# A perceiver block on eight cores: gather of the expert inputs reordered, gate constants loaded early, rows of maxima turned by fp32r products

## The chip, the cores and the metric

The kernel runs on all 8 cores of one Trainium2 chip. Four cores share one batch element; each of them computes the attention layers in full and one quarter of the output columns of the expert layer, so no core waits for another. The metric is the device time of the slowest core, in microseconds (us).

## What is computed

```python
def _L0_xattn_ref(q, k, v, mask, Wq, bq, Wk, bk, Wv, bv, Wo, bo):   # 16 heads of 32, 8192 keys
    qm, km, vm = heads(q @ Wq.T + bq), heads(k @ Wk.T + bk), heads(v @ Wv.T + bv)
    attn = softmax(where(mask, qm @ km.T / sqrt(32), -1e8))
    return merge(attn @ vm) @ Wo.T + bo

def _L0_attn_ref(x, Wq, Wk, Wv, Wo, bo):                            # 16 heads of 64, 512 keys
    return merge(softmax(q @ k.T * 64 ** -0.5) @ v) @ Wo + bo

def _L0_ffn_ref(x, gate_w, w_gate, w_up, w_down):                   # 8 experts, each takes 128 rows of 512
    affinity = transpose(softmax(x @ gate_w.T))
    gating, idx = top_k(affinity, 128)
    x_in = x[idx]
    h = silu(x_in @ w_gate.T) * (x_in @ w_up.T)
    return zeros_like(x).at[idx].add(gating[..., None] * (h @ w_down.T))

x = x + _L0_xattn_ref(layernorm(x), ctx, ctx, mask, ...)            # x: 2 x 512 x 512, ctx: 2 x 8192 x 512
x = x + _L0_attn_ref(layernorm(x), ...)
x = x + _L0_ffn_ref(layernorm(x), ...)
```

## The kernel before

All data is float32. Where a product must be as exact as float32 but cheap, an operand is split into a high part that float32r holds and a low part, and three fp32r products replace one fp32 product. Names that end in `_hi` and `_lo` are these parts. `g["ps"]` is the whole PSUM, 8 banks of 512 columns.

Each stage is a block with one hand-written program per engine. An engine runs its instructions in the order in which they are written, and the engines meet only at semaphores (`wait_ge`, `then_inc`). Nothing reorders the work but this text.

The stages in order of time:

- `project_context` forms keys (all 16 tiles of the context) and the queries, and stores them in DRAM.
- `cross_attention` first forms the values, then runs over 16 heads. For a head, `leading` computes products of high parts, from which VectorE takes the maximum of every query (`look`, L777), and `tensor_reduce` (L782) leaves them in `m["row"]`, one column for each block of 128 queries. `turn(n)` (L605 to L610) makes a row out of these columns: four TensorE products with the identity as moving operand and a 2-column stationary operand whose first column is ones. ScalarE's `take_row` copies the result into two rows of the query operand, so that the score product (L638) subtracts mask and maximum by itself. `values` (L654, L656) adds the weighted values.
- `output_projection`, `normalise_rows`, `self_projections`: dense products.
- `self_attention` runs over 16 heads of 64. `max_product` (L1137) computes the scores once for the maxima, `read_max` (L1286) reduces them into `m["mx"]`, `turn_maxima` (L1145) turns four columns into one row as above, `read_row` (L1291) copies it into the query operand; `scores` (L1158, L1159) and `values` (L1173) follow.
- `routed_experts`. Head: the rows are normalised and turned (`turn_rows`, L1448), `logit_strips` (L1458) and `logits` (L1464) give the gate's logits, a softmax follows, two transposes (L1535) bring the affinities into lists, and VectorE finds the 128 largest of each list in 16 rounds (L1684, L1687). Then flags, prefix sums (L1541 to L1545), and `m["sel"]` (L1707): for each of 4 blocks q of 128 rows and each of the 8x128 slots a 0 or 1. The gather is a product of rows with `sel`: 8 banks n (bank n holds feature block n % 4 of the experts' half n // 4), each the sum of 4 blocks q times the parts `row_hi` and `row_lo`, 64 products of 512 columns in all (L1557). `slots_of(q)` (L1469) multiplies `sel` with `aux` (index and gate value in parts): 32 products with a moving operand of 4 columns. Then 64 parts of expert weights pass: `hidden` (L1487), `turn` (L1497), `down` (L1506).

VectorE waits for `consts` at 48, that is for three transfers: `tok_col`, `tok_row` and `pick`, whose issue stands behind that of the first four weight transfers. TensorE waits for `landed` at 32 (`gw`, `gw_fold`) ahead of the first strip product.

## Time and profile before

| | us |
|---|---|
| median of 3 runs (lowest, highest) | 1829.64 (1814.91, 2058.35) |
| the profiled execution | 1816.52 |
| its span on the slowest core (first to last instruction) | 1814.7 |
| span of the eight cores | 1797.0 to 1814.7 |
| TensorE busy on that core | 1712.6 (94%) |
| weight loads / VectorE / ScalarE / GpSimd busy | 992.6 / 1146.4 / 971.4 / 794.2 |

The profiled execution is 1.8 us longer than its span; a time saved in the span is saved in the execution. In the rows, PE is TensorE's products, PEld its weight loads, DVE VectorE, ACT ScalarE, POOL GpSimd, SPq the queue that issues DMAs. A brace such as [0.78 <-DVE x] is idle time ahead of the instruction and what ended it. A product of fp32 operands is recorded as two instructions, one of fp32r operands as one; both operand types are printed as f32. `128*2 128x128` reads: stationary operand 128 partitions by 2 columns, moving operand 128 partitions by 128 columns.

### The profile page before, as it was taken

Reading aid. Unit: us, or ns where it says so; the run is one execution under the profiler, and the core shown is the slowest. Engines: PE = TensorE matmul, PEld = TensorE weight load, DVE = VectorE, ACT = ScalarE, POOL = GpSimd, SP = SyncE. Lnnn points to the kernel's source line nnn. Section 1 sums busy time; section 2 is a strip of 40 time slices with the busy share of each in tenths; the row PEclk is TensorE's granted clock in tenths of the full one; section 3 lists DMA queues with packets and bytes.
Section 4 is the critical chain, followed back from the end, with each engine's and each line's share of the span. In section 5 each row is a group of like instructions: output and inputs, shape, how many; then the busy total and the mean of one; then the engine's idle time right before and its main releaser. Section 6 shows DMA issues by size and latency. Waiting matters only on the chain. (4 is left out here: it accounts for less than half of the span.)

```text
span 1814.7 us, 24043 instructions; the slowest of 8 cores (1797.0 to 1814.7 us)
## 1 busy us (share of the span) xinstructions
PE 1712.6 (94%) x9075; PEld 992.6 (55%) x9075; DVE 1146.4 (63%) x1184; ACT 971.4 (54%) x1576; POOL 794.2 (44%) x353
## 2 busy tenths in 40 slices
PE   7999889999999999999999999999789996799999
PEld 5778677773333333333333333333576554688887
DVE  5866434545777777777777677742643775577776
ACT  3433233335666666666666666676333542266665
POOL 0100000005989998899998898995000111100000
PEclk9999999998999999999999999999799997799999
DMA  8899898659554355545435555330365314199994
GB/s 279 258 283 274 253 229 203 186 151 192 117 121 89 89 113 116 122 110 116 94 90 118 110 127 110 81 88 1 124 230 159 108 35 137 80 302 330 332 334 168
DMA packets 171239, 293.12 MB, mean 162 GB/s; under 512 B 14130, under 2 KB 92722, under 8 KB 157746
## 3 DMA queue, kind: packets, MB, share of 16 engines
q1 hardware_dynamic: 171124, 291.58, 58.4%
q8 instruction: 72, 1.18, 0.3%
q14 instruction: 43, 0.35, 0.1%
HBM read 230.37 MB, written 61.16 MB: 161 GB/s over the span
## 5 line engine op out<-in xcount | busy, mean ns | idle before, releaser
L777 DVE CUSTOM_DVE_ANT_0 ps<-ps,xa_bias 128x2048 f32<-128x2048 f32 x256 | 588.7, 2300 | 266.1 <-PE ps L595 266.1
L765 POOL TENSOR_TENSOR xa_sums<-xa_p,xa_sums 128x1024 f32<-128x1024 f32 x294 | 698.7, 2377 | 86.5 <-ACT xa_p L744 50.8
L744 ACT ACTIVATE xa_p<-ps 128x512 f32<-128x512 f32 x1024 | 543.6, 598 | 269.4 <-PE ps L638 266.6
L654 PE MATMUL ps<-xa_p,xa_v 128*32 128x512 f32 x2048 | 382.6, 620 | 0.0
L656 PE MATMUL ps<-xa_p,xa_ones 128*32 128x512 f32 x704 | 378.3, 620 | 0.0
L638 PE MATMUL ps<-xa_q,xa_k 98*128 98x512 f32 x1024 | 350.9, 442 | 1.0 <-ACT xa_q L714 0.7
L638 PEld LDWEIGHTS ps<-xa_q,xa_k 98*128 98x128 f32 x1024 | 169.9, 192 | 279.9 <-ACT xa_p L744 215.0
L765 POOL TENSOR_TENSOR xa_sums<-xa_p 128x1024 f32<-128x1024 f32 x16 | 38.1, 2380 | 360.9 <-ACT xa_p L744 360.1
L595 PE MATMUL ps<-xa_km,xa_qm 32*128 32x512 f32 x1024 | 131.1, 501 | 21.0 <-DVE xa_mx L777 21.0
L1626 DVE TENSOR_TENSOR ex_w_lo<-m_parts,ex_w_hi 128x2048 fp32r<-128x2048 f32 x62 | 141.5, 2283 | 0.0
L675 PE MATMUL ps<-w_wv_hi,xa_k 128*128 128x512 f32 x480 | 123.1, 399 | 12.9 <-DVE xa_k L794 12.9
L595 PEld LDWEIGHTS ps<-xa_km,xa_qm 32*128 32x128 f32 x1024 | 49.4, 183 | 148.3 <-DVE xa_mx L777 119.9
L1584 ACT CAST ex_w_hi<-m_parts 128x2048 fp32r<-128x2048 f32 x64 | 123.1, 1925 | 0.0
L654 PEld LDWEIGHTS ps<-xa_p,xa_v 128*32 128x32 f32 x2048 | 53.5, 109 | 113.7 <-issue 79.0
L675 PEld LDWEIGHTS ps<-w_wv_hi,xa_k 128*128 128x128 f32 x480 | 89.5, 190 | 36.6 <-DVE xa_k L794 13.8
L296 ACT CAST proj_khi<-proj_kfull 128x512 fp32r<-128x512 f32 x64 | 39.6, 622 | 114.0 <-DVE proj_kfull L384 114.0
L730 ACT COPY xa_p<-ps 128x512 f32<-128x512 f32 x60 | 34.8, 588 | 106.9 <-PE ps L675 106.7
L794 DVE TENSOR_TENSOR xa_k<-c_raw,xa_k 128x2048 fp32r<-128x2048 f32 x15 | 34.3, 2289 | 85.3 <-ACT xa_k L720 85.3
L222 PE MATMUL ps<-c_hi,w_wk_hi 128*128 128x512 f32 x256 | 72.6, 409 | 14.3 <-ACT c_hi L283 13.2
L1487 PE MATMUL ps<-ex_w_hi,rt_xin_hi 128*128 128x512 f32 x256 | 75.3, 416 | 1.0 <-DVE ex_w_lo L1626 1.0
L1487 PE MATMUL ps<-ex_w_hi,rt_xin_lo 128*128 128x512 f32 x256 | 70.4, 397 | 0.0
L1487 PE MATMUL ps<-ex_w_lo,rt_xin_hi 128*128 128x512 f32 x256 | 70.1, 396 | 0.0
(230 smaller groups left out, 2138.9 us busy)
## 6 DMA issues: line engine op xcount, KB each, us to landing
m_parts<-in_w_gate_up SPq DMA_DIRECT2D x64, 1024.0 KB, 6.2
xa_k<-scr_k SPq DMA_DIRECT2D x192, 256.0 KB
c_raw<-in_ctx SPq DMA_DIRECT2D x31, 1024.0 KB, 11.5
xa_km<-scr_k SPq DMA_DIRECT2D x64, 256.0 KB, 6.2
xa_v<-scr_v SPq DMA_DIRECT2D x32, 512.0 KB, 8.8
scr_k<-proj_khi SPq DMA_DIRECT2D x15, 1024.0 KB, 9.4
scr_k<-proj_klo SPq DMA_DIRECT2D x15, 1024.0 KB, 12.6
scr_v<-xa_p SPq DMA_DIRECT2D x15, 1024.0 KB, 7.4
```

The costliest lines, as they stand in the source:

```text
L222: last = nc.tensor.matmul(g["ps"][:, f, :], weights[:, k, f * P:(f + 1) * P], tile[:, j % 2, k, :], start=(i == 0 and k == 0), stop=(i == ...
L595: last = nc.tensor.matmul(g["ps"][:, R + r, :], m["qm"][rows, n % 2, qb * P:(qb + 1) * P], m["km"][rows, n % 2, c, :], start=True, stop=True)
L638: nc.tensor.matmul(slot_bank("score", n, tile), keys, m["q"][0:ROWS_K, n % 2, :], start=True, stop=True).then_inc(s["scored"], 1)
L654: nc.tensor.matmul(g["ps"][j * XD:(j + 1) * XD, O, :], m["v"][:, n % 2, tile, :], weights(n, tile), start=(group == 0), stop=(tile + 3 >= ...
L656: nc.tensor.matmul(g["ps"][3 * XD:4 * XD, O, :], m["ones"][:], weights(n, denominator_tile(group)), start=(group == 0), stop=(group == GRO ...
L675: last = nc.tensor.matmul(g["ps"][:, t, :], tile[:, j % 2, k, t * P:(t + 1) * P], weights[:, k, :], start=(n == 0), stop=(n == 3 * KT - 1))
L744: nc.scalar.activation(m["p"][:, pair % RING, tile % 2 * BANK:(tile % 2 + 1) * BANK], g["ps"][:, SCORES + slot_of["score", n, tile] % SBAN ...
L765: nc.gpsimd.tensor_tensor(mine, m["p"][:, pair % RING, :], mine if i > 1 else m["p"][:, (n * PAIRS + on_pool[n][0]) % RING, :], ALU.add).t ...
L777: nc.vector.tensor_tensor_reduce(out=products, in0=products, in1=m["bias"][:, c].rearrange("p r x -> p (r x)"), scale=1.0, scalar=-3.0e38, ...
L1487: last = nc.tensor.matmul(g["ps"][:, GU + n % 2, :], x[:, k, e, :], w[:, k * 2 * PART:(k + 1) * 2 * PART], start=(count == 0), stop=(count ...
L1584: nc.scalar.copy(m["w_hi"][:, n % HIGHS], slot(n)[:, 0:GATE_UP]).then_inc(s["hi"], 1)
L1626: nc.vector.tensor_tensor(m["w_lo"][:, n % 2], slot(n)[:, 0:GATE_UP], m["w_hi"][:, n % HIGHS].bitcast(F32), ALU.subtract).then_inc(s["lo"], 1)
```

## The change

It has four parts. (1) `turn` and `turn_maxima` use an fp32r identity (`m["unit"]`, one small copy by ScalarE) and a stationary operand of 128 columns in place of 2 or 1. The maxima stand in one of the 128 columns, the others hold ones or zeros that one memset writes. (2) Five small constants are loaded in the first stage, three of them (`gw`, `gw_fold`, `tok_col`) taken from the routing stage; `first_row` is a new copy of `tok_row`'s first 128 columns, from which `before` and `slot` are made ahead of the softmax. VectorE and ScalarE no longer wait for `consts` ahead of the top-k. (3) `turn_rows` run earlier in TensorE's order. (4) `sel` is made by halves of four experts; the gather runs q over four open banks; the 32 small products come in one piece behind bank 5; `residual_columns` moves ahead of them.

```diff
+            for name, data in (("fold", ins["fold"]), ("gw", ins["gate_w"]), ("gw_fold", ins["gate_fold"]), ("tok_col", ins["tok_col"]),
+                               ("first_row", ins["tok_row"][:, 0:P])):
+                sp.dma_start(g[name][:], data).then_inc(s["fold"], 16)
...
-                    last = nc.tensor.matmul(out[3 * XD:ROWS_K, qb * P:(qb + 1) * P], m["row"][:, qb, :], g["ident"][:], start=True, stop=True)
+                    last = nc.tensor.matmul(out[:, qb * P:(qb + 1) * P], m["row"][:, qb, :], m["unit"][:], start=True, stop=True)
...
-                    last = nc.tensor.matmul(out[SD:SD + 1, qb * P:(qb + 1) * P], m["mx"][:, n % 2, qb:qb + 1], g["ident"][:],
+                    last = nc.tensor.matmul(out[:, qb * P:(qb + 1) * P], m["mx"][:, n % 2, qb, :], m["unit"][:],
...
+            nc.vector.memset(words(m["mx"][:]), 0.0).then_inc(s["zeros"], 1)
...
-            sp.dma_start(m["gw"][:], ins["gate_w"]).then_inc(s["landed"], 16)
-            sp.dma_start(m["gw_fold"][:], ins["gate_fold"]).then_inc(s["landed"], 16)
-            sp.dma_start(m["tok_col"][:], ins["tok_col"]).then_inc(s["consts"], 16)
-            sp.dma_start(m["tok_row"][:], ins["tok_row"]).then_inc(s["consts"], 16)
             fetch_part(sp, ins, parts, landed, 0)
             fetch_part(sp, ins, parts, landed, 1)
+            sp.dma_start(m["tok_row"][:], ins["tok_row"]).then_inc(s["consts"], 16)
...
+            pe.wait_ge(s["row_lo"], ROWS)
+            for q in range(QB):
+                pe.wait_ge(s["sel"], q + 1)
+                for n in range(KT):
+                    gather(n, q)
+            pe.wait_ge(s["sel"], 2 * QB)
+            for n in range(KT, OUTS):
                 if n == SLOT:
                     pe.wait_ge(s["gates"], 2)
-                count = 0
                 for q in range(QB):
...
+                    gather(n, q)
+                if n == SLOT - 2:
+                    slots()
...
-            dve.wait_ge(s["consts"], 16 * 3)
-            nc.vector.tensor_scalar(m["before"][:], m["tok_row"][:, 0:P], m["tok_col"][:, 0:1], None, ALU.is_gt).then_inc(s["flags"], 1)
-            nc.vector.tensor_scalar(m["slot"][:], m["tok_row"][:, 0:CAP], AWAY, None, ALU.subtract).then_inc(s["place"], 1)
```

TensorE at the head of the routing stage, before (`m_parts` are the normalised rows, `rt_gw` the gate weights; of the two names behind the arrow the left is the moving operand, the right the stationary one):

```order
L1448 MATMUL ps<-all_ident,m_parts 128x128 x8
L1458 MATMUL ps<-m_parts,rt_gw 32x128 x4
L1448 MATMUL ps<-all_ident,m_parts 128x128 x4
L1458 MATMUL ps<-m_parts,rt_gw 32x128 x4
L1464 MATMUL ps<-rt_gw_fold,ex_at 128x8
L1448 MATMUL ps<-all_ident,m_parts 128x128 x4
L1458 MATMUL ps<-m_parts,rt_gw 32x128 x4
L1464 MATMUL ps<-rt_gw_fold,ex_at 128x8
```

The same place in the changed kernel:

```order
L1454 MATMUL ps<-all_ident,m_parts 128x128 x12
L1462 MATMUL ps<-m_parts,all_gw 32x128 x4
L1454 MATMUL ps<-all_ident,m_parts 128x128 x4
L1462 MATMUL ps<-m_parts,all_gw 32x128 x4
L1468 MATMUL ps<-all_gw_fold,ex_at 128x8
L1462 MATMUL ps<-m_parts,all_gw 32x128 x4
L1468 MATMUL ps<-all_gw_fold,ex_at 128x8
```

The third and the fourth block of rows are each turned one step earlier.

VectorE from the softmax to the gate values, before:

```order
L1675 TENSOR_TENSOR rt_lists<-rt_lists,rt_mx 128x4x8 [waits rt_prob]
L1677 TENSOR_SCALAR rt_before<-ex_tok_row,rt_tok_col 128x128 [waits ex_consts]
L1678 TENSOR_SCALAR rt_slot<-ex_tok_row 128x128
L1684 MAX rt_val<-ps 40x8 [waits rt_top,rt_affturned]
...
L1707 TENSOR_TENSOR rt_sel<-rt_taken,rt_slot 128x1024 [waits rt_place]
L1707 TENSOR_TENSOR rt_sel<-rt_taken,rt_slot 128x1024 x3
L1711 COPY rt_idx_col<-ps 128x8 [waits rt_slots]
```

And in the changed kernel:

```order
L1685 TENSOR_TENSOR rt_lists<-rt_lists,rt_mx 128x4x8 [waits rt_prob]
L1691 MAX rt_val<-ps 40x8 [waits rt_top,rt_affturned]
...
L1715 TENSOR_TENSOR rt_sel<-rt_taken,rt_slot 128x512 [waits rt_place]
L1715 TENSOR_TENSOR rt_sel<-rt_taken,rt_slot 128x512 x7
L1653 TENSOR_SCALAR ex_own<-all_x,ex_pick 128x512 [waits ex_consts]
L1656 SCALAR_TENSOR_TENSOR ex_own<-all_x,ex_pick,ex_own 128x512 [waits ex_picked] x3
L1731 TENSOR_TENSOR rt_xin_lo<-ps,rt_xin_hi 128x512 [waits rt_xhi] x6
L1723 COPY rt_idx_col<-ps 128x8 [waits rt_slots]
```

The wait for `consts` moved behind `sel`, and the reading of the gate values behind six of the eight low parts.

TensorE in the gather, before, with the first block of the sum over q:

```order
L1557 MATMUL ps<-rt_sel,rt_row_hi 128x512
L1557 MATMUL ps<-rt_sel,rt_row_lo 128x512
L1469 MATMUL ps<-rt_aux,rt_sel 128x4 x8
L1557 MATMUL ps<-rt_sel,rt_row_hi 128x512
L1557 MATMUL ps<-rt_sel,rt_row_lo 128x512
L1469 MATMUL ps<-rt_aux,rt_sel 128x4 x8
```

In the changed kernel 48 products of L1556 stand in a row ahead of the small ones, and 16 behind:

```order
L1556 MATMUL ps<-rt_sel,rt_row_hi 128x512
L1556 MATMUL ps<-rt_sel,rt_row_lo 128x512
L1475 MATMUL ps<-rt_aux,rt_sel 128x4 x32
L1556 MATMUL ps<-rt_sel,rt_row_hi 128x512
L1556 MATMUL ps<-rt_sel,rt_row_lo 128x512
```

The small products went from four pieces of 8 between pairs of large ones to one piece of 32.

## Rows read from the trace of the kernel before

**Rows 1.** Stretches of the span: busy time of each engine, granted clock, DMA share

```profile
core 7: us, PE busy (x) PEld busy (x) DVE busy (x) ACT busy (x) POOL busy (x), PEclk, DMA share, GB/s
415.00:1215.00 800.00, 781.21 (x4811) 291.35 (x4811) 567.57 (x517) 524.17 (x987) 723.13 (x311) 0.98 0.51 113
...
1360.00:1500.00 140.00, 139.65 (x549) 87.34 (x548) 85.72 (x108) 63.20 (x85) 15.53 (x12) 1.00 0.34 100
...
1520.00:1553.00 33.00, 9.76 (x67) 6.37 (x67) 21.52 (x73) 10.07 (x15) 14.62 (x9) 0.51 0.82 297
1553.00:1580.00 27.00, 26.53 (x102) 22.74 (x103) 11.79 (x18) 5.13 (x9) 0.00 (x0) 0.71 0.00 0
```

**Rows 2.** Groups by line and form: count, busy us and mean ns, idle before

```profile
L638 PEld LDWEIGHTS ps<-xa_q,xa_k 98*128 98x128 f32 x1024 | 169.9, 192 | 279.9 <-ACT xa_p L744 215.0 <-issue 50.5 <-ACT xa_q L714 1.0
...
L609 PE MATMUL ps<-all_ident,xa_row 128*2 128x128 f32 x128 | 16.6, 272 | 0.7 <-ACT xa_p L730 0.7
L1145 PE MATMUL ps<-all_ident,sa_mx 128*1 128x128 f32 x128 | 16.6, 272 | 0.0
...
L609 PEld LDWEIGHTS ps<-all_ident,xa_row 128*2 128x2 f32 x128 | 9.6, 84 | 7.2 <-issue 3.8 <-ACT xa_p L730 1.1
```

**Rows 3.** Timeline of one turn in the cross attention: start, duration, instruction

```profile
1209.91 1.04 PE L609 MATMUL ps<-all_ident,xa_row 128*2 128x128 f32 x8
...
1210.88 0.73 PE L638 MATMUL ps<-xa_q,xa_k 98*128 98x512 f32 x2
1210.98 0.58 ACT L714 CAST xa_q<-ps 2x512 fp32r<-2x512 f32 x1 [0.37 <-PE ps L609]
```

**Rows 4.** Timeline of the self attention: first maxima, and one turn of TensorE

```profile
1360.57 1.89 DVE L1286 TENSOR_REDUCE sa_mx<-ps 128x1 f32<-128x512 f32 x3 [5.84 <-PE ps L1137]
...
1431.30 0.40 PE L1159 MATMUL ps<-sa_q,sa_k 65*128 65x512 f32 x1
1431.63 1.03 PE L1145 MATMUL ps<-all_ident,sa_mx 128*1 128x128 f32 x8
1432.59 1.98 PE L1173 MATMUL ps<-sa_p,v_v 128*128 128x512 f32 x4
```

**Rows 5.** Timeline of the routing stage's head

```profile
1521.27 1.97 PE L1448 MATMUL ps<-all_ident,m_parts 128*128 128x128 f32 x8 [3.80 <-DVE m_parts L1656]
...
1524.01 0.66 PE L1458 MATMUL ps<-m_parts,rt_gw 128*32 128x128 f32 x8 [0.78 <-DMA rt_gw_fold<-in_gate_fold]
...
1529.40 1.08 PE L1464 MATMUL ps<-rt_gw_fold,ex_at 128*128 128x8 f32 x4
...
1531.99 0.61 PE L1535 MATMUL ps<-all_ident,rt_lists 128*40 128x128 f32 x2 [1.50 <-DVE rt_lists L1675]
...
1534.04 0.29 DVE L1677 TENSOR_SCALAR rt_before<-ex_tok_row,rt_tok_col 128x128 bf16<-128x128 f32 x1 [2.11 <-DMA ex_pick<-in_pick]
...
1534.38 0.42 DVE L1684 MAX8 rt_val<-ps 40x8 f32<-40x256 f32 x1
```

**Rows 6.** Timeline of the gather

```profile
1552.10 4.63 DVE L1707 TENSOR_TENSOR rt_sel<-rt_taken,rt_slot 128x1024 fp32r<-128x1024 f32 x4
...
1553.47 0.77 PE L1557 MATMUL ps<-rt_sel,rt_row_hi 128*128 128x512 f32 x1 [1.90 <-DVE rt_sel L1707]
...
1556.02 0.77 PE L1557 MATMUL ps<-rt_sel,rt_row_hi 128*128 128x512 f32 x1
...
1563.70 0.78 PE L1557 MATMUL ps<-rt_sel,rt_row_hi 128*128 128x512 f32 x1
...
1568.54 0.43 PE L1557 MATMUL ps<-rt_sel,rt_row_lo 128*128 128x512 f32 x1
...
1578.78 1.09 PE L1487 MATMUL ps<-ex_w_hi,rt_xin_hi 128*128 128x512 f32 x4
```

**Rows 7.** Chain that ended last: two 128-column products, expert stage

```profile
1588.86 0.22 PE ps L1497 x2
```

**Rows 8.** Chain that ended last: from the gather's end to the third part

```profile
1578.98 0.58 ACT rt_xin_hi L1609
...
1585.78 3.08 PE ps L1487 x12
```

More of the change, by code:

```diff
@@ L605, in turn @@
             def turn(n):
+                if n == 0:
+                    pe.wait_ge(s["unit"], 1)
                 pe.wait_ge(s["maxed"], n + 1)
@@ L722, in _ @@
             split_hi(0)
+            nc.scalar.copy(m["unit"][:], g["ident"][:]).then_inc(s["unit"], 1)
             for j in range(VF):
@@ L807, in _ @@
             split_lo(0)
-            nc.vector.memset(m["row"][:], 1.0)
+            nc.vector.memset(words(m["row"][:]), 1.0)
             nc.vector.memset(words(m["q"][3 * XD:ROWS_K]), 1.0)
@@ L1062, in self_attention @@
     with ExitStack() as ctx:
-        s = semaphores(nc, ctx, "sa", "early ones unit vprod vread scored p pv ring_in ring_out row kept inv o o_hi o_lo "
+        s = semaphores(nc, ctx, "sa", "early ones zeros eye unit vprod vread scored p pv ring_in ring_out row kept inv o o_hi o_lo "
                        "w_hi w_lo biased prod added stats in0 in1 in2 in3")
@@ L1255, in read_values @@
                                ).then_inc(s["vread"], 1)
+            nc.scalar.copy(m["unit"][:], g["ident"][:]).then_inc(s["eye"], 1)
             for n in range(QB):
@@ L1451, in logit_strips @@
             def logit_strips(t):
-                if t == 0:
-                    pe.wait_ge(s["landed"], 32)
                 pe.wait_ge(s["xt"], t + 1)
@@ L1463, in logits, with slots @@
                 pe.wait_ge(s["parts"], t + 1)
-                nc.tensor.matmul(g["ps"][:, SLOT, t * E:(t + 1) * E], strips[:, t * P:(t + 1) * P], m["gw_fold"][:],
+                nc.tensor.matmul(g["ps"][:, SLOT, t * E:(t + 1) * E], strips[:, t * P:(t + 1) * P], g["gw_fold"][:],
                                  start=True, stop=True).then_inc(s["logits"], 1)
-            def slots_of(q):
+            def slots():
+                pe.wait_ge(s["aux"], 2)
                 for e in range(E):
-                    last = nc.tensor.matmul(g["ps"][:, SLOT, e * 4:(e + 1) * 4], m["sel"][:, q, e * CAP:(e + 1) * CAP], m["aux"][:, q, e, :],
-                                            start=(q == 0 and e == 0), stop=(q == QB - 1 and e == E - 1))
+                    for q in range(QB):
+                        last = nc.tensor.matmul(g["ps"][:, SLOT, e * 4:(e + 1) * 4], m["sel"][:, q, e * CAP:(e + 1) * CAP], m["aux"][:, q, e, :],
+                                                start=(q == 0), stop=(q == QB - 1))
                 last.then_inc(s["slots"], 1)
@@ L1598, in _ @@
             nc.scalar.activation(m["p"][:], m["p"][:], ACT.Exp).then_inc(s["exped"], 1)
-            act.wait_ge(s["consts"], 16 * 3)
-            nc.scalar.copy(m["aux"][:, :, :, 0], m["tok_col"][:].unsqueeze(2).to_broadcast([P, ROWS, E])).then_inc(s["hi_aux"], 1)
+            nc.scalar.copy(m["aux"][:, :, :, 0], g["tok_col"][:].unsqueeze(2).to_broadcast([P, ROWS, E])).then_inc(s["hi_aux"], 1)
             act.wait_ge(s["aff"], 2)
@@ L1658, in _ @@
             nc.vector.memset(m["all"][:], 1.0).then_inc(s["flags"], 1)
+            nc.vector.tensor_scalar(m["before"][:], g["first_row"][:], g["tok_col"][:, 0:1], None, ALU.is_gt).then_inc(s["flags"], 1)
+            nc.vector.tensor_scalar(m["slot"][:], g["first_row"][:, 0:CAP], AWAY, None, ALU.subtract).then_inc(s["place"], 1)
             nc.vector.memset(m["lists"][:], NEG).then_inc(s["aff"], 1)
@@ L1705, in _, with gates @@
             dve.wait_ge(s["place"], 3)
-            for q in range(QB):
-                nc.vector.tensor_tensor(m["sel"][:, q, :].rearrange("p (e c) -> p e c", c=CAP), m["taken"][:, q, :].unsqueeze(2).to_broadcast([P, E, CAP]),
-                                        m["slot"][:].unsqueeze(1).to_broadcast([P, E, CAP]), ALU.is_equal).then_inc(s["sel"], 1)
-            dve.wait_ge(s["slots"], QB)
+            for half in (slice(0, E // 2), slice(E // 2, E)):
+                for q in range(QB):
+                    nc.vector.tensor_tensor(m["sel"][:, q, :].rearrange("p (e c) -> p e c", c=CAP)[:, half],
+                                            m["taken"][:, q, half].unsqueeze(2).to_broadcast([P, E // 2, CAP]),
+                                            m["slot"][:].unsqueeze(1).to_broadcast([P, E // 2, CAP]), ALU.is_equal).then_inc(s["sel"], 1)
+            dve.wait_ge(s["consts"], 16 * 2)
+            residual_columns()
+            def gates():
+                dve.wait_ge(s["slots"], 1)
+                nc.vector.tensor_copy(idx_col[:], found[:, 0]).then_inc(s["gates"], 1)
+                nc.vector.tensor_reduce(gate[:], found[:, 1:4].rearrange("p a e -> p e a"), AX_X, ALU.add).then_inc(s["gates"], 1)
             found = g["ps"][:, SLOT, 0:4 * E].rearrange("p (e a) -> p a e", a=4)
-            nc.vector.tensor_copy(idx_col[:], found[:, 0]).then_inc(s["gates"], 1)
-            nc.vector.tensor_reduce(gate[:], found[:, 1:4].rearrange("p a e -> p e a"), AX_X, ALU.add).then_inc(s["gates"], 1)
-            residual_columns()
             for n in range(OUTS):
+                if n == SLOT - 1:
+                    gates()
                 dve.wait_ge(s["xhi"], n + 1)
```

46 lines of the change are left out of this document (21 added, 25 removed).

## The prediction

> **What bounds the kernel now.** I read the stretches first. In the cross attention TensorE is busy 781 of 800 us and in the self attention 139.65 of 140 [rows 1]: every product taken out of its order there shortens the kernel, so long as no engine behind it becomes the bound. GpSimd is the nearest, 723 of 800. In the routing stage the picture is another: from 1520 to 1553 TensorE works 9.8 of 33 us and at the lower of its two clocks (granted 0.51, 1.2 GHz), and the mean of 0.71 over the gather says that it stays there for part of it [rows 1]. There the chain counts: gate, softmax, 16 rounds of top-k on VectorE, flags, `sel`, gather, first experts. Behind it TensorE is the bound again to the end.
>
> The profiled execution took 1816.5 us; the sum is made against it. The three timed runs have their median at 1829.6 and their lowest at 1814.9, so the profiled one stands near the low end, and the same program may well be 13 us above it. What this measurement can tell from no change is about 2%, here 36 us, more than anything below.
>
> **Part 1, the turns.** A turn is four fp32 products of 128 moving columns, recorded as eight [rows 3]: 128 records in each attention for 16 heads [rows 2]. In the cross attention the next score product starts 0.97 us behind the turn's first record [rows 3]; in the self attention 0.96 lie between the turn's start and the value products [rows 4]. Eight records at 0.11 are 0.88, so some 0.09 is transition. The changed turn has four fp32r products, each one record, with a load of 128 columns in place of 2 or 1. No row before has an fp32r product of 128 moving columns. The bounds: not below 0.11 each, the pace of products of the same shape that each bring a 128-column load (0.22 for two) [rows 7]; and 0.22 each, if this form streams no quicker than the fp32 product it replaces. The first load is open, since it waits for the maxima: a load takes 192 ns with 128 columns and 84 with 2 [rows 2], 0.11 more. So 4 x 0.11 + 0.11 + 0.09 = 0.64 us, 0.33 less; at the upper bound 1.08, 0.11 more. I take the lower, because fp32r products are one record where fp32 ones are two, and because the pace in [rows 7] looks like that of the load, not of the stream. 32 turns x 0.33 = **10.5 us**, all on TensorE's path. Who waits behind: ScalarE's copy starts at 1210.98 once the turn has ended [rows 3] and would start earlier. GpSimd needs 48 us of a head's 53 (723 of 800 for 15 heads) and has room for 0.33.
>
> The Trainium skill ("TensorE: Matmul & The Clock Gate", section "LDWEIGHTS (loading the stationary operand)") states that a load takes its number of columns divided by 1.2 ns, however many rows it has; that speaks against this part, for a turn's loads grow from 2 to 107 ns each. The rows agree in the difference, 108 ns. If all four stood open, a turn would take 0.64 + 3 x 0.11 = 0.97 and nothing would be gained; with one open it is the 0.64 above.
>
> New beside it: two copies of the identity by ScalarE, about 0.2 us each, and memsets of 512 and 1024 columns. VectorE sat idle 5.84 us ahead of the first maximum of the self attention [rows 4], and the memset there, perhaps 1 us, fits; without that cover it would cost its 1 us once. In the cross attention they stand ahead of products that take longer. Nothing.
>
> **Part 2, constants.** Four more DMAs, 0.13 MB, in the first stage stand behind the third context tile's; their issue costs SP about 0.5 us each while it has nothing due. Nothing, at most 1 us if a later tile is delayed. In the routing stage VectorE waited 2.11 us for `pick` and began the top-k at 1534.38, though the lists had been turned by 1531.99 + 0.61 = 1532.60 [rows 5]. Without the wait, and with `before` and `slot` made earlier while VectorE has time, the top-k starts at 1532.64: **1.7 us**. `consts` is now waited for behind `sel`, some 20 us later, when `pick` has long landed; behind it queue `residual_columns` and the low parts, which aren't due yet.
>
> **Part 3, the order of the head.** The first strip product waited 0.78 us for `gw_fold`'s landing, and the last logits ended at 1529.40 + 1.08 = 1530.48 [rows 5]. I walk the new order with the durations of these rows, a turned 128-column piece at 0.21 (1.97 for eight with the last one's latency): turns 0 to 2 from 1521.27 to 1523.84, strip 0, turn 3 until 1524.95, strip 1, logits 0, strip 2, logits 1 until 1526.4, strip 3 until 1527.1, its copy by VectorE until 1527.45, logits 3 until 1528.1. The last copy no longer waits for a late turn 3. **2.4 us**; between 1 and 3, as each hop is a semaphore between engines. Part 2 and 3 are one chain, so they add: 4.1 us.
>
> **Part 4, the gather.** `sel` comes in halves, four of the old take 4.63 us, 1.2 each [rows 6]; a half takes about 0.65, so the first product starts **0.55 us** earlier behind the same chain. Before, the gather ran from 1553.47 to 1578.78, 25.3 us [rows 6]. Four times two large and eight small products took 2.55 us (1553.47 to 1556.02) at the low clock: large ones at 0.43 leave 0.21 for a small one. Then 11 large ones from 1563.70 to 1568.54, 4.84 us, at the low clock, and 44 or so until 1578.78 at 0.227. The clock thus rose 4.8 us after the small products had stopped and did not rise in the 10.2 us in which they were mixed in. Now large products stand in a row from the start; each block q has eight of them, 3.4 us, against 0.65 for its half of `sel`, so VectorE isn't waited for. If the clock rises as it did behind the small ones: 4.8 us for 11, 53 x 0.227 = 12.0, and 32 small ones at the high clock at 0.11 (half of 0.21) = 3.5. Together 20.3: **5.0 us less**. The gate values are read while bank 6 is gathered (8 x 0.227 = 1.8 us), which hides VectorE's two reads of 0.2. Bounds: 6.5 less if the clock rises after 2 us; 1.6 less if the small products bring it down again and the last 16 go at 0.44. Behind the gather the chain to the third part (last bank's copy at 1578.98, third part at 1585.78) hangs on the last bank [rows 8], in both kernels alike, so all of it shows.
>
> **Sum.** 10.5 + 4.1 + 0.55 + 5.0 = 20.2; 1816.5 - 20.2 = 1796.3, **1796 us**.
>
> **Rivals.**
> 1. *The loads stand open.* Each 128-column load waits for the product ahead of it; a turn takes 0.97 as before. For: the first load is certainly open. Against: [rows 7] has such loads at a pace of 0.11. 1816.5 - 9.7 = 1807. This is where the skill's rule on load time would lead, if nothing hid it.
> 2. *fp32r of 128 columns streams like fp32*, 0.22 each. For: all fp32r rows of this kernel that show its speed have 512 moving columns. Against: one record where there were two. +0.11 x 32 = 3.5: 1816.5 - 9.7 + 3.5 = 1810.
> 3. *The clock falls with the small products.* Their 3.5 us hardly fill the array, and before, such a mixture didn't raise the clock. The last 16 products cost 16 x (0.44 - 0.227) = 3.4 more, the first two parts' 24 products 10.6 instead of 5.4, of which the chain of [rows 8] hides 1.4: 3.8. 1796 + 7.2 = 1803.
> 4. *Slower: both 1 and 2.* Every turn product waits for its load and then streams at 0.22: 4 x 0.33 + 0.09 = 1.41, 0.44 more than 0.97; 14.1 us over 32 turns, against 9.7 won in the routing: 1816.5 + 4.4 = 1821. It decides for slower once a turn costs 0.30 us more than before. Against: two features that [rows 7] doesn't show would have to meet.
> 5. *It doesn't do what it says:* the top-k starts no earlier since another wait (the turned lists) comes late. At most 4 us back: 1800.
>
> **How the numbers follow.** Forecast 0.50, rival 1 0.12, rival 2 0.17, rival 3 0.10, rival 4 0.04, rival 5 0.07. Range: the low end is the forecast with the clock rising early, a turn quicker than the pace I took and a run as quick as the fastest, 1789; the high end takes in rivals 1, 2, 3 and 5 and most of the 13 us by which the same program can be slower than its profiled execution: 1822. Faster by over 2% needs 1793 against the median: 0.10, a forecast met from below. Slower by over 2% begins at 1866, 45 us above rival 4: 0.02, for what I haven't seen. Within 2%: 0.88.
>
> **What would show it.** The turns: next to L613 and L1152, 64 records each of about 272 ns or less, and starts 0.11 apart; 0.22 apart is rival 2, 0.11 plus idle of the loader rival 1. The first top-k maximum 9.0 us behind the first turned row block, in place of 1534.38 - 1521.27 = 13.1. The gather's 96 products from first to last in about 20 us, with the change from 0.43 to 0.227 between products near the twelfth, and the small ones 0.11 apart; the clock low behind them is rival 3. A head's period in the cross attention shorter by 0.33, in the self attention by 0.32. The prediction would be wrong altogether if TensorE were not the bound of the cross attention but followed GpSimd or ScalarE: then 5 us of the turns' gain would stay away.

## The result, and the profile after

The changed kernel takes **1794.5 us** (median of 4, 1790.7 to 1796.5) against 1818.5 for the kernel before (median of 3, 1814.9 to 1829.6); the ratio of the means is 0.985, 95% interval 0.980 to 0.990. The forecast was 1796, and the time is in its range; a gain, but under 2%. In most series, of either kernel, one to three executions were 60 to 250 us longer than the rest; they are left out of all medians and comparisons here.

The profiled execution went from 1816.5 to 1794.4 us, its span from 1814.7 to 1792.5. Core 7 is the slowest in both, so its stages can be subtracted. They are cut at the first record of each turn, line or load:

| stage on core 7, us | before | after | difference |
|---|---|---|---|
| start to first turn of the cross attention | 413.1 | 414.6 | +1.5 |
| its first to its last turn (15 heads) | 796.8 | 786.1 | -10.6 |
| to the first turn of the self attention | 156.7 | 159.2 | +2.6 |
| its first to its last turn (15 heads) | 116.8 | 108.8 | -8.0 |
| to the first turned row | 37.9 | 37.4 | -0.5 |
| to the first MAX8 | 13.1 | 10.4 | -2.7 |
| to the first gather load | 19.1 | 18.3 | -0.8 |
| to the first hidden load | 25.1 | 21.6 | -3.5 |
| to the end | 236.2 | 236.1 | 0 |

The differences are taken before rounding. The +2.6 between the attentions belongs to no part of the change: over the eight cores this stage takes 155.2 to 158.9 us before and 155.7 to 159.2 after, with medians of 156.3 and 156.6.

The medians over eight cores, where no single core's luck counts: cross attention 789.8 to 784.5, self attention 116.8 to 108.8, head (first turned row to first MAX8) 11.7 to 9.3, lists to gather 19.1 to 18.3, gather 25.2 to 20.3. (The expectations below count both attentions to the start of the last record of the last turn, 0.8 us more with old turns and 0.3 to 0.4 more with new ones: 790.6 and 784.8, 117.5 and 109.2.)

**The windows** of the changed kernel, cut at its own stages (the same columns as [rows 1]; in the routing stage the cuts differ, so its clock is not compared by them):

```profile
core 7: us, PE busy (x) PEld busy (x) DVE busy (x) ACT busy (x) POOL busy (x), PEclk, DMA share, GB/s
415.00:1200.00 785.00, 765.48 (x4725) 286.20 (x4723) 567.52 (x516) 521.50 (x979) 717.34 (x309) 0.98 0.52 114
1345.00:1460.00 115.00, 114.18 (x418) 75.73 (x419) 73.15 (x93) 54.30 (x74) 17.43 (x13) 0.97 0.47 131
1506.00:1532.00 26.00, 8.89 (x58) 6.08 (x58) 18.38 (x65) 9.90 (x14) 14.60 (x9) 0.50 0.95 318
1532.00:1553.50 21.50, 19.36 (x97) 16.35 (x98) 12.69 (x26) 3.24 (x6) 0.00 (x0) 0.82 0.17 68
```

TensorE is still busy nearly throughout both attentions; none of the other engines took over. **The groups by line** that answer to [rows 2]:

```profile
L613 PE MATMUL ps<-xa_unit,xa_row 128*128 128x128 f32 x64 | 10.5, 287 | 0.7 <-ACT xa_p L735 0.7
L1152 PE MATMUL ps<-sa_unit,sa_mx 128*128 128x128 f32 x64 | 10.4, 285 | 0.3 <-DVE sa_mx L1294 0.3
L613 PEld LDWEIGHTS ps<-xa_unit,xa_row 128*128 128x128 f32 x64 | 8.4, 190 | 4.6 <-issue 3.5 <-ACT xa_p L735 1.1
```

Half as many records, each as long as before (285 against 272 ns), and loads that grew from 84 to 190 ns. The mean of one says nothing of what a turn costs here; the starts do. **One turn in the cross attention**, in the timeline (to set beside [rows 3]):

```profile
1200.03 0.17 DVE L787 TENSOR_REDUCE xa_row<-xa_mx 128x4 fp32r<-128x16 f32 x1
...
1200.40 0.50 PE L642 MATMUL ps<-xa_q,xa_k 98*128 98x512 f32 x1
1200.51 0.65 PEld L613 LDWEIGHTS ps<-xa_unit,xa_row 128*128 128x128 f32 x4
1200.74 0.56 PE L613 MATMUL ps<-xa_unit,xa_row 128*128 128x128 f32 x4
...
1201.14 0.96 PE L642 MATMUL ps<-xa_q,xa_k 98*128 98x512 f32 x2
```

The maxima are ready at 1200.20, before the score product ahead of the turn has begun, and the first load starts at 1200.51 while that product streams. The next score follows 0.40 us behind the turn (0.97 in [rows 3]). **One turn in the self attention** ([rows 4] has the old one):

```profile
1426.57 0.69 DVE L1294 TENSOR_REDUCE sa_mx<-ps 128x1 fp32r<-128x512 f32 x1 [0.30 <-PE ps L1142]
...
1427.07 0.39 PE L1166 MATMUL ps<-sa_q,sa_k 65*128 65x512 f32 x1
...
1427.31 0.66 PE L1152 MATMUL ps<-sa_unit,sa_mx 128*128 128x128 f32 x4
...
1427.81 1.93 PE L1180 MATMUL ps<-sa_p,v_v 128*128 128x512 f32 x4
```

Here the last maximum ends at 1427.26 and the turn starts 0.05 behind it; 0.50 us to the value products against 0.96. From turn to turn, a head takes 6.80 us here and 7.39 before. **The head** of the routing stage, against [rows 5]:

```profile
1506.11 2.82 PE L1454 MATMUL ps<-all_ident,m_parts 128*128 128x128 f32 x12 [3.79 <-DVE m_parts L1664]
...
1510.49 0.66 PE L1462 MATMUL ps<-m_parts,all_gw 128*32 128x128 f32 x8
...
1511.08 0.60 PE L1468 MATMUL ps<-all_gw_fold,ex_at 128*128 128x8 f32 x2
...
1513.31 1.08 PE L1468 MATMUL ps<-all_gw_fold,ex_at 128*128 128x8 f32 x4
...
1515.89 0.62 PE L1541 MATMUL ps<-all_ident,rt_lists 128*40 128x128 f32 x2 [1.50 <-DVE rt_lists L1685]
...
1516.54 0.42 DVE L1691 MAX8 rt_val<-ps 40x8 f32<-40x256 f32 x1 [0.71 <-PE ps L1541]
```

No DMA is named as a releaser any more, and MAX8 starts 0.03 us behind the turned lists. **The gather**, against [rows 6]:

```profile
1534.01 4.91 DVE L1715 TENSOR_TENSOR rt_sel<-rt_taken,rt_slot 128x512 fp32r<-128x512 f32 x8
...
1534.84 0.77 PE L1556 MATMUL ps<-rt_sel,rt_row_hi 128*128 128x512 f32 x1 [1.36 <-DVE rt_sel L1715]
...
1538.82 0.50 PE L1556 MATMUL ps<-rt_sel,rt_row_lo 128*128 128x512 f32 x1
...
1547.80 3.63 PE L1475 MATMUL ps<-rt_aux,rt_sel 128*128 128x4 f32 x32
...
1551.29 0.49 PE L1556 MATMUL ps<-rt_sel,rt_row_hi 128*128 128x512 f32 x1
...
1552.83 0.63 PE L1556 MATMUL ps<-rt_sel,rt_row_hi 128*128 128x512 f32 x1
...
1556.19 0.40 PE L1556 MATMUL ps<-rt_sel,rt_row_hi 128*128 128x512 f32 x1
...
1556.66 1.09 PE L1493 MATMUL ps<-ex_w_hi,rt_xin_hi 128*128 128x512 f32 x4
```

Products start 0.43 us apart at first (granted clock half, 1.2 GHz) and 0.23 from 1538.82 on (2.4 GHz), 4.0 us into the gather. The 32 small ones take 3.49 us. Then the clock falls again, at 1552.7 on this core, for nine products; cores 5 and 6 show the same and take 21.3, the other five take 20.1 to 20.3.

### The profile page after: what moved, and what is told of

It reads as the page before. It is cut to its first block and busy times, and to the rows that moved or that the text cites. A ratio compares the mean times of both kernels' runs of the same rounds, so it can differ in the third digit from the quotient of the medians.

```text
span 1792.5 us, 23792 instructions; the slowest of 8 cores (1779.8 to 1792.5 us)
## 1 busy us (share of the span) xinstructions
PE 1692.4 (94%) x8947; PEld 986.6 (55%) x8947; DVE 1148.2 (64%) x1189; ACT 973.6 (54%) x1578; POOL 794.0 (44%) x353
```

## The experiments

"Low-clock time" is the sum of the stretches with a granted clock of half within a stage, from the trace's clock records, core by core.

### Each half of the change alone

The kernel before with the new turns and nothing else:

```diff
-    last = nc.tensor.matmul(out[3 * XD:ROWS_K, qb * P:(qb + 1) * P], m["row"][:, qb, :], g["ident"][:], ...)
+    last = nc.tensor.matmul(out[:, qb * P:(qb + 1) * P], m["row"][:, qb, :], m["unit"][:], ...)
-    last = nc.tensor.matmul(out[SD:SD + 1, qb * P:(qb + 1) * P], m["mx"][:, n % 2, qb:qb + 1], g["ident"][:], ...)
+    last = nc.tensor.matmul(out[:, qb * P:(qb + 1) * P], m["mx"][:, n % 2, qb, :], m["unit"][:], ...)
```

> The kernel before with the new turns alone (maxima rows turned by fp32r products in both attentions; gather, constants and head order as before). Theory: the turns carry most of the gain, about 0.6 us each on 31 turns, less what the clock takes back in cross attention: first to last turn of cross attention 782 to 787 us on every core as in the changed kernel (788 to 798 before), self attention 109.1 us (117.5 before), the gather 25.2 us as before, the time about 1808 us. Rival (the gain of cross attention is the chance of the low clock stretches, and the turns give the forecast 0.33 each): cross attention back at 788 us or more at equal low-clock time, self attention 113 us, the time about 1814 us or above.

Measured: 1800.3 us median, ratio 0.989 (0.983 to 0.995) to the kernel before in the same session. Counted as in the expectation: cross attention 784.8 us (782 to 787), self attention 109.2, gather 24.5. The turns' gain is there in full without the rest, and the rival's 113 us is not.

The changed kernel with the same lines reverted:

> The changed kernel with the old turns (fp32 products with one and two columns): what is left is the gather by halves, the small products behind it, the early constants and the order of the head. Theory: the parts are on separate stretches and add up, so from the turn of the rows to the first hidden product it is as in the changed kernel (head 9.3 us, lists to gather 18.3, gather 20.3: 8.1 us less than before), cross attention 788 to 798 and self attention 117.5 us as before, the time about 1810 us. Rival on the first stage: the four early loads delay the projections, so the first turn of cross attention comes 3 to 4 us later than before (414 us against 410) also here, and the time is 1812 to 1814 us.

Measured: 1805.3 and 1805.8 us; the kernel before had its median at 1816.7. Cross attention 790.7, self attention 117.5, as before; head 8.6, lists to gather 18.3, gather 21.3, together 7.8 us less than before. By stages the halves add up. By whole times they do not exactly (11 and 16 us against 22 for both, by the profiled executions), since the slowest core carries up to 12 us of luck with the first stage and the clock. As for the first stage: over all cores the first turn began 412.4 us behind the start in the five profiles without the early loads and 413.3 in the nine with them, while single cores of either kind spread from 407 to 425. That is 0 to 2 us; more cannot be told.

### What a turn is made of

The new layout, all in fp32 (128 stationary columns, two-pass products):

```diff
- row=([P, QB, P], F32R), unit=([P, P], F32R)        - mx=([P, 2, QB, P], F32R), unit=([P, P], F32R)
+ row=([P, QB, P], F32),  unit=([P, P], F32)         + mx=([P, 2, QB, P], F32),  unit=([P, P], F32)
```

> The kernel before with the new layout of the turns (128 stationary columns, products of 128 columns into all 128 rows) but all in fp32: the format alone is left out. Theory: most of a turn's gain comes from the format, since an fp32 turn has four two-pass loads of 128 columns and four two-pass products, and so a turn costs what it did or more: 0.97 us or above per turn in cross attention, self attention 117.5 us or above (118 to 121 with wider loads in the open), the time 1815 to 1825 us. Rival (it is the place and number of columns that matter, the load that waits for the maxima is short either way): the turn falls to about 0.7 us in fp32 too, and self attention is at 113 us or below.

Measured: 1817.9 us in a single execution, as the kernel before; self attention 115.4. From turn to turn a head of the self attention takes 7.24 us, 0.15 less than before, where 6.80 is the changed kernel's; in the cross attention 0.08 less at equal clock (below). So the format carries most of the gain, as the theory had it; but the wide loads cost nothing, against my expectation, they even gained a little:

```profile
1441.06 0.40 PE L1164 MATMUL ps<-sa_q,sa_k 65*128 65x512 f32 x1
1441.31 1.16 PE L1150 MATMUL ps<-sa_unit,sa_mx 128*128 128x128 f32 x8
1442.31 1.88 PE L1178 MATMUL ps<-sa_p,v_v 128*128 128x512 f32 x4
```

The turn itself takes 1.00 us to the value products, 0.96 in [rows 4]; but it starts 0.25 us behind the last score product, not 0.33, and the value products behind it last 1.88 us, not 1.98. With wide operands the place costs less on both sides.

Then every turn twice in a row, in the new form and in the old:

```diff
-    for qb in range(QB):
+    for qb in list(range(QB)) * 2:
```

> The changed kernel with the four products of every turn issued twice in a row (the same result in the same bank), so the second four show what four fp32r products of 128 columns cost when no load of theirs is open. Theory (the products cost 0.11 us each, the pace of their loads, and the place almost nothing: 0.50 us from turn to values = 0.44 + 0.06): first to last turn of the self attention grows by 15 x 0.44 = 6.6 us to 116.0, cross attention by 6.6 to about 791. Rival (the products stream in half of that and the rest of the 0.50 is the open first load): 15 x 0.22 = 3.3 us, to 112.7.

> The kernel before with the four fp32 products of every turn issued twice in a row. Forecast's reading (eight records at 0.11 us are 0.88, the place costs 0.09): first to last turn of the self attention grows by 15 x 0.88 = 13.2 us to 130.7. Theory (the old products cost less than that and the place more, since fp32 products with one or two stationary columns leave an opening in the stream that the new ones don't): growth of 0.5 to 0.75 us a turn, to between 125 and 128.8 us. With the other run this splits a turn's gain into product time and place.

Measured: 1809.0 and 1850.2 us, one execution each. In the self attention a head takes 7.25 us with the new turns doubled (6.80 once) and 8.27 with the old ones doubled (7.39 once). So four new products cost **0.45 us** and eight old records **0.88**. The cross attention at equal clock says 0.42 and 0.87. One doubled turn of each, the second being the old form:

```profile
1439.13 1.11 PE L1152 MATMUL ps<-sa_unit,sa_mx 128*128 128x128 f32 x8
1440.08 1.93 PE L1180 MATMUL ps<-sa_p,v_v 128*128 128x512 f32 x4
```

```profile
1442.21 1.91 PE L1145 MATMUL ps<-all_ident,sa_mx 128*1 128x128 f32 x16
1444.05 1.98 PE L1173 MATMUL ps<-sa_p,v_v 128*128 128x512 f32 x4
```

0.95 us for eight new products, 1.84 for sixteen old records. The forecast's reading of the old turn, 0.11 a record, was right, and my theory of 0.5 to 0.75 was wrong. The new products go at 0.11 each, and their rival, 0.22 us for all four, is out. That splits the 0.59 us which a head of the self attention lost: 0.43 in the products and 0.16 in the place, and the wide fp32 turn, which changes the place alone, gave 0.15. The pace of the new products fits that of their loads; no run varies the number of columns, so that the load sets it is not shown. The Trainium skill ("TensorE: Matmul & The Clock Gate", section "LDWEIGHTS (loading the stationary operand)") gives a load as its columns over 1.2 ns, 107 ns for 128; the trace agrees as to the pace, with 0.42 to 0.45 us for four (the record of a single load is 190 ns long).

### The order of the head alone

```diff
     turn_rows(1)
+    turn_rows(2)
     logit_strips(0)
-    turn_rows(2)
+    turn_rows(3)
     logit_strips(1)
     logits(0)
-    turn_rows(3)
```

> The kernel before with the new order of the head alone (third and fourth turn of the rows one step earlier). Theory: the order is worth about 0.9 us, since a strip of logits takes 0.59 us on TensorE and the turn that moved ahead stood behind it: turn of the rows to the last logits 8.3 us (9.2 before), but the lists still wait for the constants, so that the first MAX8 moves by 0.9 us or less: 10.8 to 11.8 us behind the turn of the rows. Rival (the forecast's 2.4 us, hidden by another wait in the changed kernel): the logits end at 6.8 us. Everything else as before, the time 1815 us.

Measured: from the first turned row to the last record of the logits 6.0 to 6.3 us on all eight cores, which looks like the rival. But on all eight only the first 2.8 to 3.4 us of it were at low clock, and the kernel before has three such cores, with 6.2 to 6.4 us. **At the same clock the order is worth 0 to 0.1 us.** The five other cores of the kernel before are at low clock all through and take 8.0 (one of them) or 8.8 to 9.3, the latter with a wait for the gate weights; the changed kernel takes 7.9 to 8.0 on the eleven cores, of three profiles, that are at low clock throughout. So the part of the head that got shorter is the wait for the gate weights, 0.9 to 1.3 us on the cores that had it. And the order alone moves nothing behind it: MAX8 came 9.6 to 14.5 us behind the first turned row, 9.5 to 13.1 before, since it still waited for the constants. From that last record to MAX8 it is 2.2 to 2.5 us on all cores of the changed kernel, 2.5 to 4.3 on those of the kernel before.

### Where the clock falls

In the cross attention, the 40 cores of five profiles with new turns and the 24 of three with old ones lie on two parallel lines: length = 779.9 us + 0.451 x low-clock time, and 8.28 us less with the new turns (scatter 0.4 us). So a turn there is worth 8.28/15 = **0.55 us** at equal clock, and a microsecond at low clock costs 0.45. But the low-clock time is not equal: 23.8 us on average with old turns, 29.4 with new. The clock took back (29.4 - 23.8) x 0.451 = 2.5 us.

Behind the first head, every one of these stretches, in either kernel, starts 0.3 to 1.4 us behind the last record of `outputs`, a row of 16 small products (L625, L627) of 1.7 us; none starts behind a turn. Not every such row has one: in the changed kernel 46 of 112 (14 rows on each of eight cores). And the 224 idles of 0.58 us that TensorE has in these heads, two in each, have none within 2 us behind them. Three tries to change that row. First, in four pieces between tiles 10 and 11, VectorE's reading of them put behind the last:

```diff
+    OUT_PIECES = [(10, BEFORE), (10, BEHIND), (11, BEFORE), (11, BEHIND)]
-                        if (tile, place) == OUT_AT and n > 0:
-                            outputs(n - 1)
+                        if (tile, place) in OUT_PIECES and n > 0:
+                            outputs(n - 1, [OUT_PIECES.index((tile, place))])
```

> The changed kernel with one edit in cross attention: the small products of a head's outputs (four folds and four denominators in a row behind score 10) are put in four pieces between the score and value products of tiles 10 and 11, and the vector engine reads them one and a half tiles later. Theory A (the low-clock stretches of cross attention begin right behind that row of small products, because the engine's stream is thin there, and each costs about 0.45 us per us): with the row broken up there are fewer low stretches than the 6 to 8 per core now, first to last turn falls from 784.8 towards 775 us, the time to 1785 us. Theory B (the low stretches come from the period of a head and fall elsewhere if not there, or each small product costs its own interruption of the stream): low stretches stay at 6 to 8 per core, cross attention stays within 2 us of 784.8 or grows, since four interruptions replace one (up to 0.1 us each: up to 5 us more), the time 1792 to 1800 us.

Measured: 1840.6 us, ratio 1.012 (1.005 to 1.019), cross attention 829.8 us, low-clock time 91 us. Neither theory: at equal clock it is still 17 us longer than the changed kernel. The waits of TensorE in the cross attention say why for the greater part (one core each, 9.9 us more of them; the other 7 of the 17 stay open), first of the changed kernel, then of this one:

```profile
engine line waited for: us in total, times, longest us
PE ps L597 <- DVE xa_mx L782: 18.5, 31, 1.6
```

```profile
PE ps L598 <- DVE xa_mx L785: 26.4, 42, 1.6
PE ps L645 <- DVE xo_o L797: 2.0, 5, 0.4
```

The row of small products stood where VectorE's pass over four banks of scores (2.30 us) was still under way; with the row broken up TensorE comes to the next leading scores too early and stands idle for 0.67 us, 0.7 us behind the first piece of small products. The low stretches now begin behind that idle and the pieces around it, and last twice as long or more:

```profile
646.27 0.48 PE L645 MATMUL ps<-xa_q,xa_k 98*128 98x512 f32 x1
647.42 0.51 PE L598 MATMUL ps<-xa_km,xa_qm 32*128 32x512 f32 x4 [0.67 <-DVE xa_mx L785]
...
651.90 1.07 PE L661 MATMUL ps<-xa_p,xa_v 128*32 128x512 f32 x3
```

The last line's 1.07 us for a group that takes 0.63 at full clock is the fallen clock. A stretch begins within 2 us behind 64 of the 112 idles of this kind.

Second, the whole row put right ahead of the turn:

```diff
-    TURN_AT, OUT_AT, LAST_AT = (54, BEHIND), (10, BEFORE), (50, BEFORE)
+    TURN_AT, OUT_AT, LAST_AT = (54, BEHIND), (54, BEHIND), (50, BEFORE)
```

> The changed kernel with the row of outputs (16 small products, 1.7 us) moved from behind score 10 to right ahead of the turn, so that a head has one place with small products and not two; the vector engine's reading of them moves along. No wait is added: the sums are long done. Theory A (low stretches begin where the stream of small products is long enough, and the loads behind them stand open at each place): one place less, 0.1 us per head gained, but a row of 2.3 us: more low stretches, cross attention 785 to 795 us. Theory B (the number of such places counts, not their length): fewer low stretches, cross attention 778 to 783 us, the time about 1790 us.

Measured: 1873.5 us, ratio 1.031 (1.028 to 1.035), cross attention 857.2 us, low-clock time 138 us. Where the row was, TensorE now waits 1.57 us for VectorE, once in each head:

```profile
711.72 0.51 PE L597 MATMUL ps<-xa_km,xa_qm 32*128 32x512 f32 x4 [1.57 <-DVE xa_mx L782]
```

I had written that no wait is added; that was false for the same reason. No small products stand near this idle, and still a low stretch begins within 2 us behind 52 of the 112. Third, the row made shorter by leaving out the products with the sums (the output is then divided by too small a denominator):

```diff
-    parts = [m["sums"][:, n % 2, 0:BANK]] + ([late_sums[:, 0:BANK], late_sums[:, BANK:2 * BANK]] if n == XH - 1 else [])
+    parts = []
```

> The changed kernel without the four (in the last head twelve) products that add the sums of the weights to the denominators, so the row of outputs is half as long, about 0.85 us, and the output is divided by too small a denominator; nothing waits less. Theory A (the row of small products is what brings the clock down in cross attention): the low stretches there vanish or halve (28.6 us per core now), and the first to the last turn falls by 15 x 0.85 = 13 us and by up to another 13 us of clock, from 784.8 to between 759 and 766 us. Theory B (the low stretches do not depend on it): low time stays near 28 us, cross attention 771 to 773 us.

Measured: 1790.5 us in a single execution; cross attention 782.0 us, 2.1 us less than the changed kernel at equal clock where 13 us of products are gone; low-clock time 25.2 us. The wait that took their place (36 of 112 such idles have a low stretch begin within 2 us behind them):

```profile
693.10 0.98 PE L625 MATMUL ps<-all_fold,xa_o 128*128 128x33 f32 x8
693.91 0.48 PE L642 MATMUL ps<-xa_q,xa_k 98*128 98x512 f32 x1
695.07 0.55 PE L597 MATMUL ps<-xa_km,xa_qm 32*128 32x512 f32 x4 [0.68 <-DVE xa_mx L782]
```

So both theories of that run fall as well: it is neither the row's length nor its place alone. The row costs TensorE almost nothing, since VectorE is the next bound at this very spot. The clock falls behind the row of small products without an idle, behind an idle of 1.57 us without small products, and behind one of 0.67 us that follows small products; it does not behind the idles of 0.58 us that stand alone. The turn stands elsewhere, and so its 0.55 us were real. Why some rows are followed by a fall and others of the same kind are not stays open, and with it why the new turns have more of them; that it is a matter of when in time a head's row comes is my guess, and no run isolates it.

### The small products of the gather in pieces

```diff
-            def slots():
-                pe.wait_ge(s["aux"], 2)
-                for e in range(E):
+            def slots(pair):
+                if pair == 0:
+                    pe.wait_ge(s["aux"], 2)
+                for e in range(2 * pair, 2 * pair + 2):
...
                 for q in range(QB):
                     gather(n, q)
-                if n == SLOT - 2:
-                    slots()
+                    if n < SLOT - 1 and q % 2 == 1:
+                        slots((n - KT) * 2 + q // 2)
```

> The changed kernel with the 32 small gate products of the gather in four pieces of eight (two experts each) between the large products of the last banks, where they stood in one row of 3.49 us. Theory (the row itself brings the clock down behind it, seen on cores 5 to 7 of the changed kernel and on all eight of the one with old turns, which take 21.3 to 21.6 us against 20.1 to 20.3): with the row broken up no core falls inside the gather, all take 20.1 to 20.4 us. Rival (each piece interrupts the stream and costs about 0.1 us, and the clock falls by where the gather stands in time, not by the row): the gather takes 20.5 to 22 us, with a low stretch on some cores still. The whole time 1790 to 1797 us either way.

> The changed kernel with the small gate products in four pieces between the large ones, timed, beside the changed kernel itself. Theory (the row of small products is what lets the clock fall inside the gather): no core falls there, gather 19.7 to 20.4 us on all, and up to 1 us is won on the slowest core: 1789 to 1796 us, not to be told from the changed kernel. Rival (no fall in the first run was chance): some cores take 21.3 to 21.6 us again.

> The changed kernel again, for the spread of its time and of its low-clock stretches from one execution to the next: low-clock time in cross attention 24 to 31 us per core, as in its first profile (17 to 38 before), some cores with a fall inside the gather, the first turn of cross attention at 409 to 421 us, the time 1790 to 1797 us. If the low-clock time there is back at 17 to 38 us, the part of the gain that the clock took back was chance.

Measured: in two profiles of the split version no core of 16 falls inside the gather, which takes 19.7 to 20.3 us. Where the 32 small products stand in one row, 31 of 56 cores fall (seven profiles of kernels with that gather; six of eight in the repeat of the changed kernel) and take 21.3 to 21.7 us.

The two counts overstate what was tested. Which of the 56 cores fall can be told from when their clock had risen: all 31 on which it rose 3.56 to 4.34 us behind the gather's first load, and none of the 25 on which it rose after 4.41 to 4.85. Of the 16 cores of the split version 13 rose after 4.45 to 4.80 us, where the single row brings no fall either, and one after 4.39, between the two groups. Two rose after 3.56 and 3.58 us, and did not fall (19.7 and 19.8 us), where all ten one-row cores that rose after 3.56 to 3.64 us did (21.3 us). So that the pieces keep the clock up rests on two cores; the other 14 say nothing on it. The pieces cost nothing visible: eight small products take 0.81 us, four times that is 3.24 against 3.49. From the split version:

```profile
1546.55 0.95 PE L1476 MATMUL ps<-rt_aux,rt_sel 128*128 128x4 f32 x8
1547.36 0.49 PE L1558 MATMUL ps<-rt_sel,rt_row_hi 128*128 128x512 f32 x1
...
1556.33 0.39 PE L1558 MATMUL ps<-rt_sel,rt_row_lo 128*128 128x512 f32 x1
```

Timed beside each other: split 1792.5 us (1791.2 to 1794.3), ratio to the kernel before 0.987 (0.986 to 0.989); changed kernel 1795.2 (1793.4 to 1797.0), ratio 0.989 (0.987 to 0.990). The split version has the lowest median of the kernels that leave nothing out; the intervals overlap, so it is not shown to be faster. The repeat also confirms the low-clock time in the cross attention, 27 to 34 us per core: the clock's share was no chance of one profile.

## Why the prediction was right, and where its steps were not

**The bound.** TensorE was the bound of both attentions, as read from [rows 1]: the turns' products came off the time. What would have proved it wrong, GpSimd or ScalarE taking over, did not happen. VectorE did set a limit at one spot of each head, behind `outputs`, but no turn stands there.

**Part 1, the turns**, forecast 10.5 us. The mechanism was right and one term was not. The products were sized well: 0.88 to 0.45 us, forecast 0.88 to 0.44. But "the first load is open, since it waits for the maxima", 0.11 us on top of a transition of 0.09 as before, did not come. In the cross attention the maxima are there 0.3 us early, and the load runs under the score product ahead. In the self attention they are ready only as the turn begins, and even so the place costs 0.16 less than before, not 0.11 more. A turn is worth 0.55 us in the cross attention and 0.59 in the self attention, where 0.33 stood; over 15 heads each 8.3 and 8.0 (two heads of the self attention gained less: the second 0.21 us, and the twelfth takes 7.44 us where the others take 6.80). The clock took 2.5 of that back in the cross attention, a loss the forecast had only for the gather. That makes 13.8 net from turn to turn, and 0.5 for the last turn of the self attention (37.9 to 37.4 in the table), against 10.5.

**Rivals 1, 2 and 4** are priced by the doubled turns: loads in the open or streaming like fp32 would have made a new product 0.22 us; they cost 0.11. The upper bound of 1.08 a turn was never near.

**Parts 2 and 3, constants and order**, forecast 4.1 us, measured 2.7 on core 7 (2.4 by the medians). The constants' wait was sized well: from the last logits record to MAX8 it went from 4.3 to 2.5, 1.8 against 1.7. The order's 2.4 us were the mis-sized term. The walk left 0.27 us for a strip (1523.84 to 1524.95 holds one and a turn of 4 x 0.21); the strip of eight takes 0.59 on TensorE (1510.49 to 1511.08), and each hop to VectorE's copy and back costs in either order. What came off the logits, 0.9 us on this core, is the landing of the gate weights, which the walk had inside its 2.4. The order gave at most 0.1.

**Rival 5** did not come: the lists were in time.

**Half a `sel`**, forecast 0.55: the stage gave 0.8. Of it 0.26 us is VectorE's copy L1696, 0.22 us where the same copy took 0.48 beside a working GpSimd; that the forecast did not have, and the other 0.53 are what it had.

**Part 4, the gather**, forecast 25.3 to 20.3: measured 25.2 to 20.3 by the medians. The clock rose 4.0 us into the gather (forecast 4.8), the small ones took 3.49 (forecast 3.5). **Rival 3** was given 0.10 and came in part: the clock does fall behind the small products, but on about half the cores only, for nine products and not for all that follow, and costs 1.4 us, not 7.2; core 7 has it, so 3.5 us were won there instead of 5.0. That the mixed-in small products held the clock down in the old gather, on which the forecast built, fits (the clock rose 13.2 to 16.5 us into the gather in the five profiles with the old order, 3.6 to 4.9 us into it in the nine with the new one), but no run takes the small products alone out of the old gather.

**The first stage**, forecast nothing to 1 us: +1.5 on core 7, 0.9 in the means of fourteen profiles, within the spread of the cores.

The sum on core 7: 16.6 from the first turn to the first turned row, 2.7, 0.8 and 3.5, less 1.5 ahead, is 22.1 us against a forecast of 20.2. The time came out within 1.5 us of the forecast because errors cancelled: the turns gave 0.22 to 0.26 us each more than forecast, and the clock, the head and the gather of this core took most of it back.

## What to carry over

fp32r in place of fp32 halved the price of a product of 128 columns here, and widening its stationary operand from 1 or 2 to 128 columns cost nothing and made its place in the stream cheaper, so a short product is not made cheap by a narrow operand. Compare stages between kernels at equal granted clock only; the head's order looked worth 2 us (8.4 to 6.2 by the medians) until cores with the same clock were set side by side. And before moving a row of small products, look at which engine is still working behind it: here it hid a pass of VectorE, and breaking it up or moving it took 46 and 79 us more than the changed kernel.

## What the runs showed of the hardware

- TensorE's granted clock fell from full (2.4 GHz) to half (1.2 GHz) in the cross attention behind 1.7 us of small products without any idle (46 of 112 rows) and behind an idle of 1.57 us without small products (52 of 112), and behind none of the 224 idles of 0.58 us that stand alone in the changed kernel. A microsecond at the low clock costs 0.45 us there.
- In the gather it fell behind 3.49 us of small products on 31 of 56 cores, all those on which the clock had risen within 4.34 us of the first load. Where eight small ones (0.81 us) alternated with four large it did not fall on the two cores that had risen as early.
- A product of 128 moving columns and 128 stationary ones: 0.11 us in fp32r. In fp32 with 1 or 2 stationary columns it is 0.22, and with 128 no more than about that: a turn of four took 1.00 us to the value products, 0.96 with one column.
- One 8 x 128 copy of VectorE: 0.44 to 0.48 us on the 32 cores where GpSimd worked on a long subtraction for most of it, 0.21 to 0.22 on the 68 where GpSimd was idle.
